# Multiplying the normalised rows with gamma on GpSimd instead of VectorE, in the last stage of a graph layer with a mixture of experts

## The chip, the cores and the metric

The kernel runs on one core of a Trainium2 chip. The core has TensorE (PE, matrix products), VectorE (DVE), ScalarE (ACT) and GpSimd (POOL), a SyncE (SP) that here only issues DMAs, and 16 DMA engines that all of them share. The metric is the device time of one execution in microseconds (us); the kernel before took 932.11 us, the median of three runs from 931.54 to 932.84.

## The reference

There are 128 graphs of 128 nodes with 128 features, so 16384 rows. A layer norm, the product with each graph's adjacency and a two-layer network with an RMS norm are added to x. Then comes the mixture of experts, whose last line is what the change is about:

```python
x = x + gnn(layernorm(x), adj, ...)
x = x + ffn(layernorm(x), ...)

# the end of ffn, on u = layernorm(x); u is [128, 128, 128]:
moe = sum over the 2 chosen of 16 experts of weight * (relu(u @ w1[e] + b1[e]) @ w2[e] + b2[e])
y = u + moe
mu, var = mean(y), var(y)                              # over the 128 features
return (y - mu) / sqrt(var + 1e-5) * gamma + beta      # gamma, beta: [128]
```

## The kernel before

The work has three stages that follow one another. In the first, the graphs are handled in 32 groups of four (`GB` = 4, `NG` = 32); it ends with every row written twice, once for each of its two experts, into a table in HBM, by GpSimd's indirect DMAs (line 393). In the second, 143 tiles of 256 rows are read from that table, go through their expert and are scattered into the table `combined` (line 406). VectorE also adds beta to the kept x rows `xs` in this stage, so that beta is not needed later.

The last stage, `post_step`, runs over the 32 groups again. For group g, a tile of 128 nodes (partitions) by 4 graphs by 128 features, it does this:

- SP loads the two experts' rows of the group from `combined` (line 338, 512 KB) into one of three buffers `moe`.
- PE adds the two with identity matrices into a PSUM bank `y_ps` (lines 618 and 619) and signals `p_y`.
- DVE computes the statistics of each graph's rows from PSUM (`bn_stats`, line 1048, four instructions) and gathers them into mean and variance (`bn_aggr`, line 1063, four instructions).
- ACT takes the square root (line 759, `sd`), DVE the reciprocal (line 1034, `rs`) and the product of minus mean and `rs` (line 1039, `nb`, 4 numbers in each partition).
- ACT normalises the four graphs' rows from PSUM into `n3` (line 752, four instructions) and signals `p_n`.
- DVE multiplies with gamma, `g3 = n3 * gamma` (line 1054, one instruction of 128x512), signals `p_g`, and adds the kept rows, `o3 = g3 + xs` (line 1071, 128x512), which signals `p_o`.
- SP stores `o3` (line 344, 256 KB).

Every engine works through its own list in the order that the code writes down, and semaphores such as `p_n` order the engines against one another. The list is a software pipeline: in step t, DVE does `rs` and `nb` of group t-1, `bn_stats` of group t, `g3` of group t-2, `bn_aggr` of group t, and `o3` of group t-2; ACT does `n3` of group t-1 and then `sd` of group t; SP issues the load of group t+2 and then the store of group t-3. `pipeline` unrolls the first and last steps and puts 21 in between into a loop (7 turns of 3). The buffers `n3`, `g3`, `o3`, `moe` and the banks are rings of three. In the trace the buffers have the names of the memory that they lie in: `work` is `n3`, `xn` is `g3`, `agg` is `o3`, `bank` is `y_ps`.

GpSimd has nothing to do in the last stage; its last instructions are the scatters of the second.

Of the kernel before, what the change touches and what calls it, by code (L numbers as in the profile page):

```python
# [4 lines left out]
P = 128  # L5
NB = 128
GB = 4
NG = NB // GB
D = 128
# [14 lines left out]
RING = 3  # L24
# [5 lines left out]
def gnn_moe(nc, x, adj_t, eps, w1, b1, rms_w, w2, b2, gate_w, gate_b, w_exp, b2_exp, gamma, beta, out):  # L30
    fp32, bf16, i32, u32 = mybir.dt.float32, mybir.dt.bfloat16, mybir.dt.int32, mybir.dt.uint32
    ALU, ACT, AX = mybir.AluOpType, mybir.ActivationFunctionType, mybir.AxisListType
# [8 lines left out]
    with ctx:  # L41
        def sb(name, shape, dt=fp32):
            return ctx.enter_context(nc.sbuf_tensor(name, shape, dt))

        def sem(name):
            return ctx.enter_context(nc.semaphore(name))
# [42 lines left out]
        gamma_sb = sb("gamma_sb", [P, D])  # L89
# [55 lines left out]
        n3 = room[:, 0:RING * GB * D].rearrange("p (k j d) -> p k j d", k=RING, j=GB)  # L145
        g3 = xn
# [10 lines left out]
        late_in = sem("late_in")  # L157
# [82 lines left out]
        p_n = sem("p_n")  # L240
        p_g = sem("p_g")
        p_o = sem("p_o")
# [4 lines left out]
        def count(i, n, per=1, each=RING):  # L247
            return per * n if i is None else i * (per * each) + per * n

        def has(i, g, n=NG):  # L250
            return i is not None or 0 <= g < n

        def pipeline(eng, step, first, lead, turns, last, each=RING):
            for t in range(first, lead):
                step(None, t)
            with eng.Fori(0, turns) as i:
                for k in range(each):
                    step(i, lead + k)
            for t in range(lead + turns * each, last):
                step(None, t)  # L260
# [6 lines left out]
        P3 = (-2, 7, (NG - 2 - 7) // RING, NG + 3)  # L267
# [82 lines left out]
        @block.gpsimd  # L350
        def _(pool):
            nc.gpsimd.memset(ident[:], 0.0).then_inc(ini, 1)
            nc.gpsimd.memset(ln_eps[:], LN_EPS).then_inc(made, 1)
            nc.gpsimd.memset(ln_eps4[:], 4 * LN_EPS).then_inc(made, 1)
            nc.gpsimd.memset(rms_eps[:], RMS_EPS).then_inc(made, 1)
            nc.gpsimd.memset(ones_f[:], 1.0).then_inc(made, 1)
            pool.wait_ge(ini, 1)
            nc.gpsimd.affine_select(out=ident[:], in_=ident[:], compare_op=ALU.not_equal, fill=1.0, base=0,
                                    pattern=[[-1, P]], channel_multiplier=1).then_inc(made, 1)
            nc.gpsimd.memset(ones_b[:], 1.0).then_inc(made, 1)  # L360

            nc.gpsimd.memset(before[:], 1.0).then_inc(ini2, 1)
            nc.gpsimd.memset(upto[:], 1.0).then_inc(ini2, 1)
            nc.gpsimd.memset(rows[:], 0.0).then_inc(ini2, 1)
            nc.gpsimd.memset(pad[:], 0.0).then_inc(ini2, 1)
            nc.gpsimd.memset(carry[:, 0], 0.0).then_inc(made2, 1)
            nc.gpsimd.iota(iota_e[:], pattern=[[1, E]], base=0, channel_multiplier=0).then_inc(made2, 1)
            nc.gpsimd.iota(base_i[:], pattern=[[CAP, E]], base=0, channel_multiplier=0).then_inc(made2, 1)
            nc.gpsimd.iota(iota_ti[:], pattern=[[P, 2]], base=0, channel_multiplier=1).then_inc(made2, 1)
            pool.wait_ge(ini2, 4)  # L370
            nc.gpsimd.affine_select(out=before[:], in_=before[:], compare_op=ALU.is_gt, fill=0.0, base=0,
                                    pattern=[[1, P]], channel_multiplier=-1).then_inc(made2, 1)
            nc.gpsimd.affine_select(out=upto[:], in_=upto[:], compare_op=ALU.is_ge, fill=0.0, base=0,
                                    pattern=[[1, E], [-1, E]], channel_multiplier=0).then_inc(made2, 1)
            for k in range(RING):
                nc.gpsimd.iota(rows[:, k, :, :, D:D + 1].bitcast(i32).rearrange("p b c o -> p (b c) o"),
                               pattern=[[1, GB * TOPK], [1, 1]], base=(k - RING) * GB * TOPK,
                               channel_multiplier=NB * TOPK).then_inc(made2, 1)
            nc.gpsimd.iota(pad[:, :, D:D + 1].bitcast(i32), pattern=[[0, TH], [0, 1]], base=SKIP,
                           channel_multiplier=0).then_inc(made2, 1)  # L380
            nc.gpsimd.memset(hot[:], 0.0).then_inc(made2, 1)
            pool.wait_ge(made2, N_MADE2)

            def step(i, t):
                g = t - 3
                if has(i, g):
                    k = g % RING
                    pool.wait_ge(slot_done, count(i, g + 1))
                    pool.wait_ge(dest_done, count(i, g + 1))
                    pool.wait_ge(gap_done, count(i, g + 1))  # L390
                    pool.nop(nofuse=True)
                    for n in range(GB * TOPK):
                        nc.gpsimd.indirect_dma_start(  # L393
                            dispatched, bass.IndirectOffsetOnAxis(slot_i[:, k, n:n + 1], 0),
                            rows[:, k, n // TOPK, n % TOPK, :], None).then_inc(scattered[k], 16)

            pipeline(pool, step, *P1)

            def tile_step(i, t):
                n = t - 1  # L400
                if has(i, n, NT):
                    k = n % RING2
                    pool.wait_ge(t_out, count(i, n + 1, 1, RING2))
                    pool.nop(nofuse=True)
                    for a in range(TH):
                        nc.gpsimd.indirect_dma_start(  # L406
                            combined, bass.IndirectOffsetOnAxis(tdest[:, k, a:a + 1], 0),
                            tout[:, k, a, :], None, bounds_check=TOK * TOPK - 1, oob_is_err=False)\
                            .then_inc(t_scat[k], 16)

            pipeline(pool, tile_step, *P2, RING2)

        @block.tensor
        def _(pe):
# [350 lines left out]
        def _(dve):  # L765
# [263 lines left out]
            def post_step(i, t):  # L1029
                g = t - 1  # L1030
                if has(i, g):
                    k = g % RING
                    dve.wait_ge(p_sd, count(i, g + 1))
                    nc.vector.reciprocal(rs[:, 0, k], sd[:, 0, k, :]).then_inc(p_rs, 1)
                g = t - 1
                if has(i, g):
                    k = g % RING
                    dve.wait_ge(p_rs, count(i, g + 1))
                    nc.vector.scalar_tensor_tensor(out=nb[:, 0, k], in0=mv[:, 0, k, :, 0], scalar=-1.0,  # L1039
                                                   in1=rs[:, 0, k], op0=ALU.mult, op1=ALU.mult)\  # L1040
                        .then_inc(p_nb, 1)
                g = t
                if has(i, g):
                    k = g % RING
                    dve.wait_ge(p_y, count(i, g + 1))
                    dve.nop(nofuse=True)
                    for j in range(GB):
                        last = nc.vector.bn_stats(bn[:, 0, k, j, :], y_ps[k][:, j * D:(j + 1) * D])  # L1048
                    last.then_inc(p_bn, 1)
                g = t - 2  # L1050
                if has(i, g):
                    k = g % RING
                    dve.wait_ge(p_n, count(i, g + 1))
                    nc.vector.tensor_tensor(g3[:, k], n3[:, k],
                                            gamma_sb[:, :].unsqueeze(1).broadcast_to([P, GB, D]), ALU.mult)\
                        .then_inc(p_g, 1)
                g = t
                if has(i, g):
                    k = g % RING
                    dve.wait_ge(p_bn, count(i, g + 1))  # L1060
                    dve.nop(nofuse=True)
                    for j in range(GB):
                        last = nc.vector.bn_aggr(mv[:, 0, k, j, :], bn[:, 0, k, j, :])
                    last.then_inc(p_mv, 1)
                g = t - 2
                if has(i, g):
                    k = g % RING
                    if g >= RING:
                        dve.wait_ge(stored[k], count(i, g // RING, 16, 1))
                    dve.wait_ge(p_g, count(i, g + 1))  # L1070
                    nc.vector.tensor_tensor(o3[:, k], g3[:, k], xs[:, bass.ds(count(i, g, GB), GB), :], ALU.add)\  # L1071
                        .then_inc(p_o, 1)

            pipeline(dve, post_step, *P3)


# [29 lines left out]
```

## Time and profile before

| what | value |
|---|---|
| median of the runs | 932.11 us |
| the profiled execution: its own time | 933.07 us |
| its span in the profile | 930.6 us |
| PE busy | 822.5 us (88%) |
| DVE busy | 660.2 us (71%) |
| ACT busy | 550.2 us (59%) |
| POOL busy | 540.5 us (58%) |

The shares are averages over three stages with different limits. The last stage begins when the first load of `moe` is issued, at 833.00 us, and lasts to the end of the span; there POOL is idle, and DVE is the engine that is busy nearly all the time. The span is 2.47 us shorter than the execution's own time.

### The profile page before, as it was taken

How to read it: one execution, taken by the hardware profiler on the slowest of the kernel's cores; microseconds unless marked ns; L12 is line 12 of the kernel's file. 1: busy time of each engine (PE TensorE's matmuls, PEld its weight loads, DVE VectorE, ACT ScalarE, POOL GpSimd, SP SyncE). 2: the span in 40 equal slices, each digit the busy share in tenths (PEclk: the TensorE clock that was granted, in tenths of full speed). 3: DMA queues.
4: the chain of work that ended last, by engine and by line, in shares of the span. 5: the costliest groups of instructions: out<-in, count | busy, mean ns of one | idle time of the engine just before them, and what ended most of it. 6: DMA issues, size and time to landing. Idle time of an engine off the chain costs nothing.

```text
span 930.6 us, 22024 instructions
## 1 busy us (share of the span) xinstructions
PE 822.5 (88%) x4959; PEld 600.9 (65%) x4960; DVE 660.2 (71%) x3186; ACT 550.2 (59%) x1233; POOL 540.5 (58%) x568
## 2 busy tenths in 40 slices
PE   4899999999999999982499999999999999918774
PEld 3577777777777777772377778777777777702221
DVE  3778888888888888775166666666655666507998
ACT  2699999999999999871144333333333333305665
POOL 2006666666666666667377777777777777750000
PEclk9999999999999999995699999999999999958998
DMA  4212323222222221113677877777767777517986
GB/s 142 69 49 90 93 90 92 89 88 77 80 87 89 89 77 46 46 48 113 167 216 216 220 212 219 200 201 206 209 195 195 205 198 207 161 55 233 291 291 215
DMA packets 99155, 136.51 MB, mean 147 GB/s; under 512 B 16883, under 2 KB 55948, under 8 KB 99116
## 3 DMA queue, kind: packets, MB, share of 16 engines
q1 hardware_dynamic: 59126, 63.06, 25.3%
q10 hardware_dynamic: 22646, 38.88, 14.1%
q0 software_dynamic: 17344, 34.13, 10.7%
q8 instruction: 15, 0.25, 0.1%
q14 instruction: 24, 0.20, 0.1%
HBM read 91.21 MB, written 46.74 MB: 148 GB/s over the span
## 4 chain that ended last, share of the span: by engine, by line
PE 53%; issue 15%; POOL 11%; DMA 9%; DVE 9%; ACT 1%; POOLq 1%; DVEq 0%; SPq 0%; ACTq 0%
PE bank L441 12%; PE bank L435 12%; POOL combined L406 8%; DMA combined<-tout,tdest 8%; PE bank L599 5%; PE bank L584 4%; PE bank L524 3%; PE bank L499 3%; POOL dispatched L393 3%; PE bank L531 3%; PE bank L540 3%; DVE bn L1048 3%; PE bank L491 2%; DVE agg L1071 1%; DVE tout L1021 1%
## 5 line engine op out<-in xcount | busy, mean ns | idle before, releaser
L393 POOL DMA_INDIRECT dispatched<-rows,slot_i x256 | 253.0, 988 | 189.6 <-DVE slot_i L919 116.9
L406 POOL DMA_INDIRECT combined<-tout,tdest x286 | 281.5, 984 | 101.0 <-issue 76.2
L722 ACT ACTIVATE hid<-bank,wts 128x256 f32<-128x256 f32 x286 | 119.8, 470 | 252.1 <-PE bank L584 248.0
L599 PE MATMUL bank<-wts,hid 128*128 128x128 f32 x1144 | 165.6, 288 | 0.0
L584 PE MATMUL bank<-tut,wts 128*128 128x256 f32 x572 | 151.6, 388 | 10.6 <-DVE tut L997 8.9
L599 PEld LDWEIGHTS bank<-wts,hid 128*128 128x128 f32 x1144 | 138.4, 191 | 17.1
L441 PE MATMUL bank<-w_sb,work 128*128 128x128 f32 x1024 | 129.6, 280 | 0.0
L441 PEld LDWEIGHTS bank<-w_sb,work 128*128 128x128 f32 x1024 | 120.7, 194 | 7.7 <-issue 7.7
L435 PE MATMUL bank<-agg,w_sb 128*128 128x512 f32 x256 | 125.2, 612 | 0.0
L584 PEld LDWEIGHTS bank<-tut,wts 128*128 128x128 f32 x572 | 98.5, 192 | 23.7 <-DVE tut L997 11.2
L1021 DVE SCALAR_TENSOR_TENSOR tout<-bank,gate,tin 128x128 f32<-128x128 f32 x286 | 87.1, 347 | 33.9 <-PE bank L599 32.6
L1016 DVE COPY tdest<-tin 128x2 int32<-128x2 int32 x143 | 27.8, 194 | 92.6 <-DMA combined<-tout,tdest 92.4
L927 DVE SCALAR_TENSOR_TENSOR work<-bank,b_sb,rms_b 128x512 f32<-128x512 f32 x128 | 87.4, 744 | 0.8 <-PE bank L435 0.5
L704 ACT ACTIVATE work<-work,rms_sb 128x512 f32<-128x512 f32 x128 | 81.9, 710 | 0.4
L618 PE MATMUL bank<-moe,ident 128*128 128x512 f32 x64 | 37.4, 667 | 40.4 <-DMA moe<-combined 39.1
L997 DVE COPY tut<-bank 128x256 f32<-128x256 f32 x143 | 59.3, 415 | 19.1 <-PE bank L573 19.1
L670 ACT ACTIVATE rows<-xs,nb,rs 128x256 f32 (+1 forms) x128 | 66.4, 589 | 10.7 <-issue 7.9
L573 PE MATMUL bank<-ident,tin 128*128 128x128 f32 x286 | 55.4, 276 | 16.9 <-DMA tin<-dispatched 16.9
L435 PEld LDWEIGHTS bank<-agg,w_sb 128*128 128x128 f32 x256 | 43.8, 191 | 31.1 <-issue 31.1
L820 DVE BATCH_NORM_STATS2 bn<-xs 128x6 f32 (+1 forms) x256 | 55.5, 280 | 9.9 <-DMA xs<-in_x 6.5
L752 ACT ACTIVATE work<-bank,nb,rs 128x128 f32<-128x128 f32 x128 | 48.1, 456 | 20.6 <-DVE nb L1039 20.6
L683 ACT ACTIVATE xn<-xs,nb,rs 128x128 f32 (+1 forms) x128 | 52.3, 479 | 8.0 <-DVE nb L839 7.7
(147 smaller groups left out, 1181.8 us busy)
## 6 DMA issues: line engine op xcount, KB each, us to landing
wts<-in_w_exp ACTq DMA_DIRECT2D x143, 257.0 KB
tin<-dispatched SPq DMA_DIRECT2D x143, 132.0 KB
moe<-combined SPq DMA_DIRECT2D x32, 512.0 KB, 4.5
xs<-in_x SPq DMA_DIRECT2D x32, 256.0 KB, 2.8
adj_sb<-in_adj_t SPq DMA_DIRECT2D x32, 256.0 KB, 3.2
out<-agg SPq DMA_DIRECT2D x32, 256.0 KB, 3.1
combined<-tout,tdest POOLq DMA_INDIRECT x286
dispatched<-rows,slot_i POOLq DMA_INDIRECT x256
```

Of the source, the lines that this page charges most:

```text
L393: nc.gpsimd.indirect_dma_start(dispatched, bass.IndirectOffsetOnAxis(slot_i[:, k, n:n + 1], 0), rows[:, k, n // TOPK, n % TOPK, :], None). ...
L406: nc.gpsimd.indirect_dma_start(combined, bass.IndirectOffsetOnAxis(tdest[:, k, a:a + 1], 0), tout[:, k, a, :], None, bounds_check=TOK * TO ...
L435: nc.tensor.matmul(h_ps[c][:, :], w1_sb[:, c * P:(c + 1) * P], agg[:, t % RING], start=True, stop=True).then_inc(h_done, 1)
L441: last = nc.tensor.matmul(out_ps[:, j * D:(j + 1) * D], work[:, g % RING, c, j * P:(j + 1) * P], w2_sb[:, c, :], start=False, stop=(j == G ...
L584: last = nc.tensor.matmul(hid_ps[n % 2][:, c * TILE:(c + 1) * TILE], wts[:, k, c * P:(c + 1) * P], tut[:, n % 2, :], start=True, stop=True)
L599: last = nc.tensor.matmul(exp_ps[n % 2][:, a * D:(a + 1) * D], hid[:, n % 2, c, a * P:(a + 1) * P], wts[:, k, F + c * D:F + (c + 1) * D], ...
L670: last = nc.scalar.activation(rows[:, k, j, :, 0:D], xs[:, bass.ds(count(i, g, GB) + j, 1), :].broadcast_to([P, TOPK, D]), ACT.Identity, b ...
L704: nc.scalar.activation(z, z, ACT.Silu, scale=rms_sb[:, c:c + 1]).then_inc(s_done, 1)
L722: last = nc.scalar.activation(hid[:, n % 2, c, :], hid_ps[n % 2][:, c * TILE:(c + 1) * TILE], ACT.Relu, bias=wts[:, k, F + FC * D + c:F + ...
L927: nc.vector.scalar_tensor_tensor(out=work[:, k, c, :], in0=h_ps[c][:, :], scalar=b1_sb[:, c:c + 1], in1=rms_b[:, k], op0=ALU.add, op1=ALU. ...
L997: nc.vector.tensor_copy(tut[:, n % 2, :], tut_ps[n % 2][:, 0:TILE]).then_inc(t_ut, 1)
L1021: last = nc.vector.scalar_tensor_tensor(out=tout[:, k, a, :], in0=exp_ps[n % 2][:, a * D:(a + 1) * D], scalar=gate[:, n % 2, a:a + 1], in1 ...
```

## The change

The multiplication with gamma leaves VectorE's list and goes into GpSimd's, as a `post_step` of its own behind the scatters of the second stage. It is the same instruction on the same buffers and still signals `p_g`. GpSimd waits once for the load of gamma (`late_in`), then for each group for `p_n`, and from the fourth group on for `p_o` of the group that used the `g3` buffer three groups earlier. ACT, SP and PE keep their lists.

```diff
             pipeline(pool, tile_step, *P2, RING2)
+            pool.wait_ge(late_in, 16 * 3)
+
+            def post_step(i, t):
+                g = t - 1
+                if has(i, g):
+                    k = g % RING
+                    pool.wait_ge(p_n, count(i, g + 1))
+                    if g >= RING:
+                        pool.wait_ge(p_o, count(i, g - RING + 1))
+                    nc.gpsimd.tensor_tensor(g3[:, k], n3[:, k],
+                                            gamma_sb[:, :].unsqueeze(1).broadcast_to([P, GB, D]), ALU.mult)\
+                        .then_inc(p_g, 1)
+
+            pipeline(pool, post_step, *P3)
...
                     for j in range(GB):
                         last = nc.vector.bn_stats(bn[:, 0, k, j, :], y_ps[k][:, j * D:(j + 1) * D])
                     last.then_inc(p_bn, 1)
-                g = t - 2
-                if has(i, g):
-                    k = g % RING
-                    dve.wait_ge(p_n, count(i, g + 1))
-                    nc.vector.tensor_tensor(g3[:, k], n3[:, k],
-                                            gamma_sb[:, :].unsqueeze(1).broadcast_to([P, GB, D]), ALU.mult)\
-                        .then_inc(p_g, 1)
```

VectorE's list before, at one of the last steps behind the loop (`xn` is `g3`, `agg` is `o3`):

```order
L1034 RECIPROCAL rs<-sd 128x4 [waits p_sd]
L1039 SCALAR_TENSOR_TENSOR nb<-mv,rs 128x4 [waits p_rs]
L1048 BN_STATS bn<-bank 128x6 [waits p_y]
L1048 BN_STATS bn<-bank 128x6 x3
L1054 TENSOR_TENSOR xn<-work,gamma_sb 128x512 [waits p_n]
L1063 BN_AGGR mv<-bn 128x2 [waits p_bn]
L1063 BN_AGGR mv<-bn 128x2 x3
L1071 TENSOR_TENSOR agg<-xn,xs 128x512 [waits p_g,stored1]
```

The same step of VectorE's list now, with the changed kernel's line numbers:

```order
L1048 RECIPROCAL rs<-sd 128x4 [waits p_sd]
L1053 SCALAR_TENSOR_TENSOR nb<-mv,rs 128x4 [waits p_rs]
L1062 BN_STATS bn<-bank 128x6 [waits p_y]
L1062 BN_STATS bn<-bank 128x6 x3
L1070 BN_AGGR mv<-bn 128x2 [waits p_bn]
L1070 BN_AGGR mv<-bn 128x2 x3
L1078 TENSOR_TENSOR agg<-xn,xs 128x512 [waits p_g,stored1]
```

One instruction is gone from between the statistics and their gathering; `bn_aggr` now stands right behind the `bn_stats` whose result it waits for, and `p_g` in front of `o3` now comes from another engine.

GpSimd's list now, from its last scatter into the loop of the last stage:

```order
L406 DMA combined<-tout,tdest 32768x128
L421 TENSOR_TENSOR xn<-work,gamma_sb 128x512 [waits p_n,late_in]
L421 TENSOR_TENSOR xn<-work,gamma_sb 128x512 [waits p_n] x2
L421 TENSOR_TENSOR xn<-work,gamma_sb 128x512 [waits p_o,p_n] x3
L256 UNCONDITIONAL_BRANCH
L256 ISA
L420 REGISTER_ALU [waits p_n]
L421 TENSOR_TENSOR xn<-work,gamma_sb 128x512 [waits p_o]
```

All 32 multiplications stand behind the last scatter, each behind its own wait for `n3`; before, the list ended with that scatter.

## Rows read from the trace of the kernel before

**Rows 1.** Windows of the last stage: length; busy PE, PEld, DVE, ACT, POOL; clock, DMA share.
```profile
845.37:924.86 79.49, 56.72 (x116) 19.27 (x114) 78.39 (x360) 54.05 (x150) 0.00 (x0) 1.00 0.85 278
855.56:912.14 56.58, 41.35 (x85) 14.22 (x84) 55.78 (x253) 37.84 (x105) 0.00 (x0) 1.00 0.90 292
```
**Rows 2.** Timeline of one step: start us, duration us, engine, line, operation [idle before].
```profile
866.19 0.16 DVE L1039 SCALAR_TENSOR_TENSOR nb<-mv,rs 128x4 f32<-128x4 f32 x1
...
866.36 0.89 DVE L1048 BATCH_NORM_STATS2 bn<-bank 128x6 f32<-128x128 f32 x4
866.45 1.50 ACT L752 ACTIVATE work<-bank,nb,rs 128x128 f32<-128x128 f32 x4 [0.67 <-DVE nb L1039]
...
867.16 0.67 DVE L1054 TENSOR_TENSOR xn<-work,gamma_sb 128x512 f32<-128x512 f32 x1
867.76 0.37 DVE L1063 BATCH_NORM_AGGREGATE mv<-bn 128x2 f32<-128x6 f32 x4
868.08 0.69 DVE L1071 TENSOR_TENSOR agg<-xn,xs 128x512 f32<-128x512 f32 x1
868.16 0.30 ACT L759 ACTIVATE sd<-mv,ln_eps 128x4 f32<-128x4 f32 x1 [0.21 <-DVE mv L1063]
868.69 0.17 DVE L1034 RECIPROCAL rs<-sd 128x4 f32<-128x4 f32 x1
...
868.89 0.16 DVE L1039 SCALAR_TENSOR_TENSOR nb<-mv,rs 128x4 f32<-128x4 f32 x1
```
**Rows 3.** Chain of waits: start us, us, what ended last there; a stretch through a load.
```profile
869.55 5.38 DMA moe<-combined
...
875.05 1.12 PE bank L618 x2
...
877.14 0.89 DVE bn L1048 x4
```
**Rows 4.** DMA issues on the page: size, and median us to landing.
```profile
moe<-combined SPq DMA_DIRECT2D x32, 512.0 KB, 4.5
```
**Rows 5.** Timeline of the stage's first step, in which no gamma is due yet.
```profile
840.53 0.89 DVE L1048 BATCH_NORM_STATS2 bn<-bank 128x6 f32<-128x128 f32 x4 [22.41 <-issue]
841.53 0.38 DVE L1063 BATCH_NORM_AGGREGATE mv<-bn 128x2 f32<-128x6 f32 x4
```
**Rows 6.** Timeline in the first stage, DVE beside POOL, at four places.
```profile
100.84 0.68 DVE L897 TENSOR_TENSOR adj_sb<-adj_sb,eps_ident 128x512 f32<-128x512 f32 x1
100.96 1.39 POOL L393 DMA_INDIRECT dispatched<-rows,slot_i  x1 [0.30 <-issue]
...
113.19 0.96 POOL L393 DMA_INDIRECT dispatched<-rows,slot_i  x1 [0.30 <-issue]
113.20 0.72 DVE L897 TENSOR_TENSOR adj_sb<-adj_sb,eps_ident 128x512 f32<-128x512 f32 x1
...
115.62 0.17 DVE L919 CAST slot_i<-slot_f 128x8 int32<-128x8 f32 x1
116.60 0.96 POOL L393 DMA_INDIRECT dispatched<-rows,slot_i  x1 [2.45 <-DVE slot_i L919]
...
260.06 0.69 DVE L897 TENSOR_TENSOR adj_sb<-adj_sb,eps_ident 128x512 f32<-128x512 f32 x1
260.27 1.31 POOL L393 DMA_INDIRECT dispatched<-rows,slot_i  x1 [0.30 <-issue]
```
**Rows 7.** POOL's groups by shape: count, busy us, mean ns, idle before.
```profile
L364 POOL MEMSET rows<- 128x3168 f32 x1 | 2.7, 2729 | 0.0
L373 POOL TENSOR_SCALAR_AFFINE_SELECT upto<-upto 128x256 f32<-128x256 f32 x1 | 0.5, 501 | 0.0
...
L358 POOL TENSOR_SCALAR_AFFINE_SELECT ident<-ident 128x128 f32<-128x128 f32 x1 | 0.3, 284 | 0.1
```
**Rows 8.** Chain of waits: the end of the kernel, the last group.
```profile
924.86 0.17 DVE nb L1039
...
926.64 0.70 DVE xn L1054
```

## The prediction

> **What bounds the kernel now.** I read the stages first. Only the last one is touched, and there VectorE is busy 78.39 of 79.49 us, while GpSimd does nothing [rows 1]. That window runs from `nb` of group 1 to `nb` of group 31, 30 steps, so a step takes 2.65 us on average; inside the loop it takes 868.89 - 866.19 = 2.70 us, from one `nb` to the next [rows 2]. The timeline shows what a step is: VectorE goes through `nb`, `bn_stats`, the gamma product, `bn_aggr`, `o3`, `rs` without a gap worth naming, and ScalarE waits 0.67 us for `nb` before it may normalise [rows 2]. Then I read the chain of waits, to see what stands right behind VectorE. It leaves VectorE once in a while for a load: issued at 869.55, used by TensorE at 875.05, and the statistics that it feeds start at 877.14, only a moment after TensorE is through [rows 3]. The 16 DMA engines are at 0.90 in the loop [rows 1]. So VectorE sets the pace, with the loads close behind.
>
> **What the change removes.** VectorE loses one instruction of 0.67 us in each step, but not all of that. The product fills the time in which `bn_aggr` waits for the statistics: from the start of `bn_stats` to that of `bn_aggr` it is 867.76 - 866.36 = 1.40 us with the product in between [rows 2], and 1.00 us in the first step, where there is none [rows 5]. The saving is 0.40 us, and VectorE's list would take 2.70 - 0.40 = 2.30 us for a step.
>
> **What is late next, if nothing hinders the two engines.** Three other bounds stand close. ScalarE's round: `nb` to the end of `n3` takes 866.45 + 1.50 - 866.19 = 1.76, `sd` 0.30, `rs` to `nb` 0.20 [rows 2], 2.26 us and some 0.05 for hand-overs. The DMA engines: 0.90 of 2.69 us (56.58 over 21 steps) [rows 1] would be full at 2.42 us. The load's round: SP issues it behind the store of an earlier group, 0.78 us after that group's `o3` has ended at 868.77 [rows 2, 3]; to TensorE's start it takes 5.50, to `bn_stats` 2.09 [rows 3], and from there to the end of `o3` 1.00 + (868.08 - 867.76) + 0.69 = 2.01 [rows 2, 5]. That is 10.38 us, and it spans four steps (the load of group g stands behind the store of g-6 in SP's list, whose `o3` lies in VectorE's step g-4): 2.60 us a step with this slow load, 2.35 with the median landing of 4.5 [rows 4]. Unhindered, a step would lie between 2.35 and 2.60; I take 2.5, which is 30 x (2.65 - 2.5) = 4.5 us saved. It is not 30 x 0.67.
>
> **What it adds.** The last stage of this trace has no arithmetic on GpSimd, so its price has to be bounded. Below: the affine select, one input, takes 284 ns for 128 elements and 501 for 256 [rows 7], 1.70 ns each, so 0.94 us for 512. Above: a second input as one more pass at the memset's 2729 / 3168 = 0.86 ns adds 0.44, so 1.38. I take 1.15, between the two. Alone this would fit: `n3` is ready at 1.76 behind its `nb`, and `o3` of that group stands in VectorE's list in the step after the next `bn_aggr`, so GpSimd has nearly two microseconds.
>
> The Trainium skill has a measured price for such an instruction (GPSIMD Engine Reference, section Elementwise — side-by-side cycle accounting): 4497 ns for an addition of two inputs of 2048 elements. In proportion that is an estimate of 1.12 us for 512, and the forecast below would come out 0.9 us lower by it; no run here shows it yet.
>
> **What the two engines do to each other.** This is the term that decides. In the first stage VectorE has a product with both inputs in SBUF (line 897, 0.68 us), and GpSimd issues indirect DMAs beside it. Where a DMA begins 0.12 us after that product, it takes 1.39 us in place of 0.96: it is held until the product is over, less 0.13 us of its own start. Where it begins 0.21 us after it, with 0.48 us left, it takes 1.31: 0.35 longer, again what is left less 0.13. These are two of 17 such pairs, all alike. And where the DMA comes first, by 0.01 us, the DMA keeps its 0.96 and the product takes 0.72 [rows 6]. That is no sharing in proportion. The one that comes second stands until the first is done, in both directions.
>
> After the change VectorE has two instructions per step with both inputs in SBUF: `o3`, 0.69 us, and `nb`, 0.16 us but on ScalarE's round. What a product on GpSimd does to them no row shows. The ends are nothing, and all of its 1.15 us; the nearest rows are those of line 897, and I take all of it. Counted from `nb` of one step, with the 0.40 us gone: `o3` starts at 868.08 - 866.19 - 0.40 = 1.49 and ends at 2.18; `n3` ends at 1.76 and GpSimd wants to start; the next `nb` is due 0.81 after `o3` has begun, at 2.30 [rows 2]. So GpSimd arrives during `o3` and stands until 2.18, takes the memory before `nb` comes, and keeps it for 1.15 - 0.13 + some 0.05 for the hand-over, until 3.25. Only then comes `nb`, and `n3`, the next product and everything else hang on it. The waiting `nb` has `bn_stats`, `bn_aggr` and `o3` queued behind it on VectorE, and ScalarE waits for it too. The step is 3.25 us.
>
> The Trainium skill has this as a rule (SBUF — State Buffer, section Who interferes with whom): a VectorE instruction with two SBUF inputs and a GpSimd instruction that reads SBUF take a shared port in turn, the second waiting for the whole of the first. The same section says that a `tensor_tensor` was not seen to hold up GpSimd's DMAs; by that, nothing of this trace would have warned of the wait, and the sum would be the unhindered 928.3. The trace differs from this second part, by 0.43 us [rows 6], and the measurement decides.
>
> **The sum.** 30 steps of 3.25 are 97.5 us where 79.5 were, +18.0. At the end, from `n3` of the last group on, a product of 0.70 us that began within 0.03 of ScalarE's end [rows 8] becomes one of 1.15 that starts some 0.25 later (between nothing and 0.51, below): +0.7. Together +18.7. The profiled execution took 933.07 (span 930.6 and 2.47 around it), 0.96 above the median of the runs; it would take 951.8, and the median 950.8. With GpSimd at 0.94 the step is 3.04 and the time 932.1 + 11.7 + 0.5 = 944.3; at 1.38 it is 3.48, and 932.1 + 24.9 + 0.9 = 957.9. The forecast's own range, with a little for the hand-overs, is 943 to 960.
>
> **Rivals.** *GpSimd comes too late to get in front.* If its start lies more than 2.30 - 1.76 = 0.54 us behind `n3`, `nb` goes first, and the product then runs beside `bn_stats` and `bn_aggr`, which have one SBUF input or none, and is over before `o3`. For it: in the first stage a DMA of GpSimd starts 0.81 us after the VectorE result that it waits for (115.79 to 116.60). Against it: 0.30 of these is the gap that stands before every such DMA, also without a wait [rows 6]; 0.51 is left, and a plain product has fewer preparations. The step is then the unhindered one: 932.1 - 4.5 + 0.7 = 928.3, between 923.8 (2.35) and 931.3 (2.60). The same time follows if a product on GpSimd and a two-input instruction on VectorE simply don't meet, against rows 6. Both together: 0.20, of which 0.03 ends within the bound of no change.
>
> *The gain is eaten by the loads, or the two engines share rather than block.* Then `nb` is held for no more than its own length, `o3` and the product stretch each other by some 0.3, and VectorE's list takes about 2.6, as the load's round does: 932.1 - 1.5 + 0.7 = 931.3. For it: the DMA engines at 0.90 [rows 1]. Against it: the stretch by exactly the remaining time [rows 6]. 0.08.
>
> *The forecast*, 0.72: slower by 12 to 28 us.
>
> **Chances.** What a measurement of this kernel can tell from no change is about 0.2%, 1.9 us. Faster by more: 0.17. Within: 0.03 + 0.06 = 0.09. Slower: 0.72 and the rest of the second rival, 0.74. The range that should hold the time 8 times in 10 leaves out the faster half of the first rival and the slow end: 928 to 960.
>
> **What would show it.** Right: steps of about 3.2 us, `nb` beginning or ending with GpSimd's product instead of 0.2 us behind `rs`, GpSimd's product beginning where `o3` ends, and the chain running `o3`, GpSimd, `nb`, `n3`; the DMA share in the loop falling to about 0.90 x 2.69 / 3.25 = 0.75; `bn_aggr` 1.0 us behind the start of `bn_stats`. The wait is mis-sized if only GpSimd's duration differs. Wrong: `nb` still 2.3 to 2.6 us after the one before and 0.16 long, with GpSimd's product lying beside `bn_stats`; then the DMA share would be near 1 and TensorE's wait for loads the last to end.

## The result, and the profile after

The changed kernel takes 950.7 us (median of 8 runs, 949.66 to 952.55), the kernel before 932.63 in the same session (8 runs). The ratio is 1.019, with a 95% interval of 1.0177 to 1.0203: 1.9% slower. The forecast was 950.8.

The groups of the last stage, by shape (count, busy us, mean ns, idle time before):

```profile
L421 POOL TENSOR_TENSOR xn<-work,gamma_sb 128x512 f32<-128x512 f32 x32 | 42.8, 1337 | 67.0 <-ACT work L766 67.0
...
L1053 DVE SCALAR_TENSOR_TENSOR nb<-mv,rs 128x4 f32<-128x4 f32 x32 | 31.0, 968 | 1.1
...
L1078 DVE TENSOR_TENSOR agg<-xn,xs 128x512 f32<-128x512 f32 x32 | 21.9, 683 | 2.7 <-POOL xn L421 2.3
```

`nb` works on four numbers in each partition. It took 0.16 us [rows 2] and now takes 0.97. By the record nothing of that is a wait for a semaphore, since it stands in the duration and not in the idle time before it. `o3`, a hundred times larger, is as fast as it was. The timeline of one step (start us, duration us), which answers to [rows 2]; its last two rows are cut by the end of the window:

```profile
855.21 0.88 DVE L1062 BATCH_NORM_STATS2 bn<-bank 128x6 f32<-128x128 f32 x4
855.38 1.51 ACT L766 ACTIVATE work<-bank,nb,rs 128x128 f32<-128x128 f32 x4 [1.31 <-issue]
856.20 0.38 DVE L1070 BATCH_NORM_AGGREGATE mv<-bn 128x2 f32<-128x6 f32 x4
856.49 0.66 DVE L1078 TENSOR_TENSOR agg<-xn,xs 128x512 f32<-128x512 f32 x1
856.76 0.30 ACT L773 ACTIVATE sd<-mv,ln_eps 128x4 f32<-128x4 f32 x1
...
856.96 1.31 POOL L421 TENSOR_TENSOR xn<-work,gamma_sb 128x512 f32<-128x512 f32 x1 [1.69 <-ACT work L766]
857.10 0.18 DVE L1048 RECIPROCAL rs<-sd 128x4 f32<-128x4 f32 x1
...
857.31 0.98 DVE L1053 SCALAR_TENSOR_TENSOR nb<-mv,rs 128x4 f32<-128x4 f32 x1
...
858.22 0.48 DVE L1062 BATCH_NORM_STATS2 bn<-bank 128x6 f32<-128x128 f32 x2
858.38 0.46 ACT L766 ACTIVATE work<-bank,nb,rs 128x128 f32<-128x128 f32 x1 [1.31 <-issue]
```

GpSimd's product ends at 856.96 + 1.31 = 858.27; `nb` was issued at 857.31 and ends at 858.29, in the same moment; ScalarE goes on at 858.38. The step is `n3` (1.51 and 0.09 before it), 0.07 until GpSimd starts, its 1.31, and 0.02: 3.00 us. In the loop it is a little more, up to 3.17. VectorE's list is shorter, as it should be (`bn_aggr` starts 0.99 us after `bn_stats`), but VectorE stands in the middle of it. The chain of waits (start us, us, what ended last there) doesn't name GpSimd for this; here is another step, inside the loop:

```profile
878.95 0.06 DVE nb L1053
879.01 0.05 issue
879.08 0.82 issue
879.90 0.89 DVE bn L1062 x4
```

The time for which `nb` stands appears there as 0.82 us of "issue", that is, of waiting for nothing that the profile shows.

The end of the program is the other difference. These are the rows for the line in which the engines meet at the end: the time from which GpSimd's queue drains, and the moment at which SP, having seen the last store land, comes there. First the kernel before, then the changed one (operation, min/median/max ns, first and last start us):

```profile
L41 POOLq DRAIN  x1: 18927/18927/18927, 819.3 to 819.3; - x1
...
L41 SPq COMPARE_BRANCH  x1: 37/37/37, 930.2 to 930.2; - x1
```

```profile
L41 POOLq DRAIN  x1: 7767/7767/7767, 940.3 to 940.3; - x1
...
L41 SPq COMPARE_BRANCH  x1: 38/38/38, 944.5 to 944.5; - x1
```

Before, the drain was over at 838.2, long before the end. Now it is over at 948.1, and the last store at 944.5: GpSimd has no more work, but the program waits 3.6 us for it. In both kernels the drain ends some 6.45 us after GpSimd's last instruction (the last product ends at 940.36 + 1.26 = 941.62).

The two spans, 930.6 and 948.3 us, differ by 17.7. From the end of `nb` of group 1 to that of group 31 it was 925.02 - 845.53 = 79.49 us, and is now 938.69 - 846.02 = 92.67: 13.2 us, 3.09 a step. From there to the end of the last `o3` it is 0.6 more, and from there to the end of the span 5.9 in place of 2.47, so 3.4 more. The remaining 0.5 lies ahead of the end of `nb` of group 1; 0.3 of it is there already when the stage's first `bn_stats` starts (840.53 us before [rows 5], 840.87 now).

### The profile page after: what moved, and what is told of

Read it like the earlier page. It is cut to its first block, busy times and chain, and to the rows that moved or that the text cites. A ratio compares the mean times of both kernels' runs of the same rounds, so it can differ in the third digit from the quotient of the medians.

```text
span 948.3 us, 22083 instructions
## 1 busy us (share of the span) xinstructions
PE 822.4 (87%) x4959; PEld 601.0 (63%) x4960; DVE 668.7 (71%) x3154; ACT 547.2 (58%) x1233; POOL 585.6 (62%) x600
## 4 chain that ended last, share of the span: by engine, by line
PE 54%; issue 15%; DMA 9%; POOL 8%; DVE 8%; ACT 3%; POOLq 1%; DVEq 0%; SPq 0%; ACTq 0%
PE bank L455 12%; PE bank L449 12%; DMA combined<-tout,tdest 8%; POOL combined L406 6%; PE bank L613 5%; PE bank L598 5%; PE bank L538 3%; PE bank L513 3%; PE bank L554 3%; PE bank L545 3%; DVE bn L1062 2%; PE bank L505 2%; PE bank L522 2%; DVE tout L1035 1%; DVE agg L1078 1%
## 5 line engine op out<-in xcount | busy, mean ns | idle before, releaser
L421 POOL TENSOR_TENSOR xn<-work,gamma_sb 128x512 f32<-128x512 f32 x32 | 42.8, 1337 | 67.0 <-ACT work L766 67.0
```

## The experiments

**Is it the two inputs of `nb`?** In e1, mean and variance go to a free PSUM bank, so `nb` has only one input in SBUF; `sd` reads the variance there too. Everything on GpSimd stays. Between the lines shown, others are left out:

```diff
+        mv3 = bank[3][:, 0:RING * GB * 2].rearrange("p (k j o) -> p k j o", k=RING, j=GB)
...
-                    nc.vector.scalar_tensor_tensor(out=nb[:, 0, k], in0=mv[:, 0, k, :, 0], scalar=-1.0,
+                    nc.vector.scalar_tensor_tensor(out=nb[:, 0, k], in0=mv3[:, k, :, 0], scalar=-1.0,
...
-                        last = nc.vector.bn_aggr(mv[:, 0, k, j, :], bn[:, 0, k, j, :])
+                        last = nc.vector.bn_aggr(mv3[:, k, j, :], bn[:, 0, k, j, :])
```

> The changed kernel, but bn_aggr writes mean and variance into a free PSUM bank, so that nb (line 1053) has one input in SBUF and one in PSUM; sd reads the variance there. GpSimd's products stay as they are. Theory (nb stands because both of its inputs are in SBUF while GpSimd reads SBUF): nb is back at about 0.17 us in place of 0.98, a step at 2.4 to 2.6 us in place of 3.09, the time at 950.7 - 30 x 0.6 = about 933 us; what is left above an unhindered 928 is the end of the program. Rival (the step is long because n3, GpSimd and o3 follow each other through semaphores, and nb's 0.98 only records a late operand): nb and the step stay as they are, 950 us.

It took 935.96 us (before in the same session 933.43; ratio 1.0022, 1.0006 to 1.0038), 15 us less than the changed kernel. Its rows by shape:

```profile
L422 POOL TENSOR_TENSOR xn<-work,gamma_sb 128x512 f32<-128x512 f32 x32 | 45.0, 1406 | 50.2 <-ACT work L767 50.2
...
L1063 DVE BATCH_NORM_STATS2 bn<-bank 128x6 f32<-128x128 f32 x128 | 28.6, 285 | 29.8 <-issue 22.5 <-PE bank L634 7.1
L1079 DVE TENSOR_TENSOR agg<-xn,xs 128x512 f32<-128x512 f32 x32 | 24.9, 777 | 2.6 <-POOL xn L422 2.3
...
L1054 DVE SCALAR_TENSOR_TENSOR nb<-bank,rs 128x4 f32<-128x4 f32 x32 | 5.2, 161 | 1.1
```

`nb` is back at 0.16 us beside the same products; the data chain through GpSimd is as it was. So it is the second input in SBUF that makes it stand. The steps are 2.62 us on average, a little more than the expected 2.4 to 2.6, and the time is 3 us above the expected 933. The average hides two kinds of step. Most take between 2.15 and 2.53 us, and there VectorE's shorter list shows. Five take 3.8 to 5.0, and there VectorE waits for TensorE (7.1 us in the whole stage). In four of them TensorE had waited 1.10 to 1.26 us for a load, and `o3`, which still has both inputs in SBUF, then begins behind a GpSimd product and stands too: one that began at 859.73, beside a product from 859.20 to 860.46, took 1.28 us in place of 0.69. The fifth is TensorE's clock: behind 2.24 us without work its granted clock averaged 0.57 from 870 to 874 us, so it was mostly at the lower of its two levels, 1.2 GHz, and its products for one group took 3.4 us in place of 2.0. With the PSUM bank `nb` is free, but `o3` is free only as long as it comes first.

**Is it who comes first?** In e2 GpSimd starts the product of a group only when `nb` of the next group is done:

```diff
                     pool.wait_ge(p_n, count(i, g + 1))
+                    pool.wait_ge(p_nb, count(i, min(g + 2, NG) if i is None else g + 2))
```

> The changed kernel with one more wait: GpSimd begins the product of group g only when nb of group g+1 is done. Theory (blocking, decided by who comes first): nb is never held, the product lies beside bn_stats and bn_aggr, step 2.4 to 2.6 us, time about 933 us, faster than the changed kernel although GpSimd waits longer. Rival (the length of the way n3, GpSimd, o3 sets the step): a later start makes it longer, 951 us or more.

935.94 us (ratio 1.0021, 1.0007 to 1.0035). One more wait, and 15 us less. A step of it:

```profile
881.12 0.16 DVE L1054 SCALAR_TENSOR_TENSOR nb<-mv,rs 128x4 f32<-128x4 f32 x1
...
881.29 0.89 DVE L1063 BATCH_NORM_STATS2 bn<-bank 128x6 f32<-128x128 f32 x4
881.37 1.51 ACT L767 ACTIVATE work<-bank,nb,rs 128x128 f32<-128x128 f32 x4 [0.95 <-DVE nb L1054]
881.44 1.27 POOL L422 TENSOR_TENSOR xn<-work,gamma_sb 128x512 f32<-128x512 f32 x1 [1.36 <-DVE nb L1054]
...
882.28 0.38 DVE L1071 BATCH_NORM_AGGREGATE mv<-bn 128x2 f32<-128x6 f32 x4
...
882.88 0.69 DVE L1079 TENSOR_TENSOR agg<-xn,xs 128x512 f32<-128x512 f32 x1 [0.22 <-POOL xn L422]
```

The product lies beside `bn_stats` and `bn_aggr`, takes 1.27 us, and disturbs neither. VectorE now waits some 0.27 us a step for it before `o3` (0.22 in this one); the steps are 2.57 us, the 2.30 of VectorE's list and that wait. The time is again 3 us above the expected 933.

**Does it need the data chain at all?** e3 and e9 are the kernel before, with VectorE doing all its products, and GpSimd doing additional work that nobody reads: a product of the same size in e3, a fill with zeros in e9.

```diff
+                    pool.wait_ge(p_n, count(i, g + 1))
...
+                    # e3
+                    nc.gpsimd.tensor_tensor(scratch[:], xs[:, bass.ds(count(i, g, GB), GB), :],
+                                            gamma_sb[:, :].unsqueeze(1).broadcast_to([P, GB, D]), ALU.mult)
...
+                    # e9, scratch [P, 1536]
+                    nc.gpsimd.memset(scratch[:], 0.0)
```

> The kernel before, VectorE with all its products, and beside it GpSimd multiplies rows of xs with gamma into a buffer that nothing reads, once per group, started by the same p_n. Theory (blocking): the product starts 0.07 us behind n3, at 1.83 us after nb began, just before o3 (1.89); o3 stands until 1.83 + 1.27 = 3.10, ends at 3.79, and the next nb follows 0.12 later: steps of 3.9 us in place of 2.65, +37 us, and +3.5 us at the end of the program: about 973 us. Rival (only the data chain through GpSimd costs): nothing waits for the result, the steps stay at 2.65, about 936 us with the end of the program.

> As e3 (the kernel before with GpSimd working on a buffer that nothing reads, once per group), but GpSimd only writes: it fills 128x1536 with zeros, an estimated 1.37 us from 2729 ns for 3168, about as long as a product. Theory (only GpSimd's reading stands against a VectorE instruction with two SBUF inputs): nb stays at 0.16, steps of 2.65, and the drain at the end makes 938 us. Rival (any GpSimd instruction does): held as in e3, steps of 3.4, 960 us.

e3: 960.89 us (ratio 1.0296, 1.0267 to 1.0325). e9: 936.39 (932.68 before; ratio 1.004, 1.0027 to 1.0054). A step of e3, then one of e9:

```profile
881.43 0.69 DVE L1087 TENSOR_TENSOR agg<-xn,xs 128x512 f32<-128x512 f32 x1
...
881.58 1.66 POOL L423 TENSOR_TENSOR scratch<-xs,gamma_sb 128x512 f32<-128x512 f32 x1 [1.79 <-ACT work L768]
...
882.04 0.17 DVE L1050 RECIPROCAL rs<-sd 128x4 f32<-128x4 f32 x1
882.24 1.02 DVE L1055 SCALAR_TENSOR_TENSOR nb<-mv,rs 128x4 f32<-128x4 f32 x1
...
883.19 0.88 DVE L1064 BATCH_NORM_STATS2 bn<-bank 128x6 f32<-128x128 f32 x4
```

```profile
880.96 0.69 DVE L1086 TENSOR_TENSOR agg<-xn,xs 128x512 f32<-128x512 f32 x1
880.98 1.38 POOL L424 MEMSET scratch<- 128x1536 f32 x1 [1.31 <-ACT work L767]
...
881.57 0.17 DVE L1049 RECIPROCAL rs<-sd 128x4 f32<-128x4 f32 x1
881.77 0.16 DVE L1054 SCALAR_TENSOR_TENSOR nb<-mv,rs 128x4 f32<-128x4 f32 x1
```

No data goes from GpSimd to anyone in e3, and still `nb` stands until 883.26, when the product ends at 883.24. The product itself, beginning 0.15 us after `o3` with 0.54 left, takes 1.66 in place of some 1.26: 0.40 more, what is left less 0.13, as line 897 and the DMAs had it [rows 6]. In e9 the fill takes 1.38 us, lies across `o3` and `nb`, and neither notices. So of these two it is the instruction that reads SBUF that holds `nb`. The Trainium skill says the same (SBUF — State Buffer, section Who interferes with whom: contention with a GpSimd instruction that reads SBUF, not with one that only writes), and both runs agree (`nb` at 1.02 and at 0.16 us). My 973 for e3 was too much: I had the product come just ahead of `o3`, but behind a held `nb` it comes a little earlier, 1.62 us after `nb`'s end (879.81 to 881.43) where it was 1.73 [rows 2], and the product comes second and stands behind it. The steps are 3.44 us, not 3.9.

**The end.** e4 is the kernel before with one tiny instruction for GpSimd behind the last `o3`. e5 is the changed kernel with the last three products back on VectorE.

```diff
+            pool.wait_ge(p_o, NG)                                       # e4
+            nc.gpsimd.memset(scratch[:], 0.0).then_inc(p_x, 1)          # scratch [P, 1]
```
```diff
-                if has(i, g):                                           # e5, GpSimd
+                if has(i, g, NG - 3):
...
+                if i is None and NG - 3 <= g < NG:                      # e5, VectorE, behind bn_stats
+                    dve.wait_ge(p_n, g + 1)
+                    nc.vector.tensor_tensor(g3[:, k], n3[:, k], ..., ALU.mult).then_inc(p_g, 1)
```

> The kernel before with one more instruction: GpSimd sets one number per partition to zero when the last o3 is done. Theory (GpSimd's drain at the end of the program lasts 6.45 us after its last instruction and is now on the path): the memset ends about 928.3 us into the span, the drain 6.45 later, and the span ends near 934.9 in place of 930.6: 936.9 us. Rival (the 3.4 us more at the end of the changed kernel are the last store's): no change, 932.6 us.

> The changed kernel, but the products of the last three groups (29 to 31) are VectorE's again, so that GpSimd is through some 10 us before the end. Theory (GpSimd's drain of 6.45 us at the end of the program is on the path of the changed kernel and can be covered): 3.4 us less at the end, two steps without a held nb (0.9), and 0.6 less behind the last n3: 950.7 - 4.9 = 945.8 us. Rival (the end belongs to the last store): only 1.5 less, 949.2 us.

e4 took 938.28 us (933.43 before; ratio 1.0051, 1.0036 to 1.0067): a memset of one number per partition costs 4.9 us, where 4.3 was expected. e5 took 945.82 us; the expectation was 945.8. The rows of line 41 again, e4 and then e5:

```profile
L41 POOLq DRAIN  x1: 6587/6587/6587, 929.7 to 929.7; - x1
L41 SPq COMPARE_BRANCH  x1: 38/38/38, 931.8 to 931.8; - x1
```

```profile
L41 POOLq DRAIN  x1: 7823/7823/7823, 932.9 to 932.9; - x1
...
L41 SPq COMPARE_BRANCH  x1: 38/38/38, 944.2 to 944.2; - x1
```

In e4 the drain ends at 936.3, 6.45 us after the memset (929.76 + 0.10), and 4.5 after the last store was seen. In e5 it is over at 940.7 and hidden.

**Versions that could beat both.** e6 is e2, and e7 is e1, each with the last three products on VectorE. e10 is e7, and e12 is e6, with SP's stores one step later, so that a load stands behind the store of the group seven before it, not six, and so behind the wait for an `o3` that is a step older. e8 and e11 are controls: the kernel before with the PSUM bank of e1, and with the later stores.

```diff
-                g = t - 3                      # SP: the store
+                g = t - 4
...
-            pipeline(sp, post_step, *P3)
+            pipeline(sp, post_step, *P3[:3], NG + 4)
```

> The later start of GpSimd (as in e2) together with the last three products on VectorE (as in e5). If both terms are as found, 935.9 - 3.7 of drain - 0.6 behind the last n3 = 931.6 us, 0.2% under the kernel before. If the drain can't be covered: 936 us.

> Mean and variance in PSUM (as in e1) together with the last three products on VectorE. Theory: 936.0 - 3.7 - 0.6 = 931.7 us, with VectorE now waiting for TensorE and loads in some steps (7 us in e1). If the drain can't be covered: 936 us.

> e7, and SP issues each store one step later, so that the load of a later group no longer stands behind the wait for o3 of the same step. Theory (with nb free, steps of 2.6 us are set by the round of the loads through SP's list): steps fall to about 2.45, where the DMA engines are full, 30 x 0.15 = 4.5 us less than e7: 927 us, faster than both kernels. Rival (the DMA engines themselves, or VectorE's list with o3 stretched, set the 2.6): the same as e7, 931.7 us.

> The kernel before (all products on VectorE, GpSimd idle) with mean and variance in PSUM as in e1. Control for e1, e7 and e10: if the gain there comes from nb no longer standing behind GpSimd, nothing changes here, 933.7 us, within 0.2%. If writing or reading these numbers in PSUM were itself faster, the time would fall by some us.

> The kernel before with SP's stores one step later, as in e10. Theory (there VectorE's list sets 2.65 us a step and the loads are just behind it): no change beyond 0.3%, 931 to 934 us. Rival (the loads' round sets the pace of the kernel before as well): 30 x 0.1 to 0.2 less, 928 to 930 us, and e10's gain would not need GpSimd.

> e6 with the stores one step later. In e6 VectorE waits 0.27 us a step for GpSimd before o3, so its list of 2.30 + 0.27 = 2.57 sets the step, not the loads. Theory: no gain over e6, 930 us. Rival (the loads set e6's 2.58): as e10, 926 to 927 us.

| kernel | us | before there | ratio and interval | us a step |
|---|---|---|---|---|
| e6, late start, last three on VectorE | 930.16 | 933.95 | 0.9968 (0.9956 to 0.998) | 2.58 |
| e7, PSUM, last three on VectorE | 932.35 | 933.95 | 0.9983 (0.9973 to 0.9994) | 2.62 |
| e10, e7 with later stores | 926.55 | 933.95 | 0.9922 (0.9909 to 0.9935) | 2.45 |
| e12, e6 with later stores | 930.03 | 932.68 | 0.9968 (0.9956 to 0.9979) | 2.57 |
| e8, before with PSUM | 933.03 | 932.68 | 1.0009 (0.9999 to 1.0019) | 2.65 |
| e11, before with later stores | 932.97 | 932.68 | 1.0 (0.9988 to 1.0012) | 2.65 |

Against its expectation e6 is 1.4 us lower; the others are within 0.7 of theirs. The controls don't move, so neither the PSUM bank nor the later stores are worth anything by themselves. In e12 VectorE's list with its wait for GpSimd sets 2.57, and freer loads don't help. In e7 `nb` is free, VectorE's list is short, and the loads are what is left; there the same edit, e10, is worth 5.8 us. In the trace VectorE's wait for TensorE falls from 5.9 to 1.8 us, and the 32 `o3` together from 25.7 to 23.0 us, since fewer of them come behind a product. The window from 860 to 910 us, first the changed kernel, then e10 (busy PE, PEld, DVE, ACT, POOL; clock, DMA share, GB/s):

```profile
860.00:910.00 50.00, 32.02 (x65) 11.07 (x66) 47.50 (x178) 27.13 (x81) 21.65 (x17) 1.00 0.80 254
```

```profile
860.00:910.00 50.00, 39.16 (x82) 13.58 (x81) 44.73 (x221) 33.81 (x102) 30.12 (x21) 1.00 0.96 316
```

If the load's round no longer hinders, the DMA engines at 0.96 leave little beyond e10: full, they would allow some 2.35 us a step (an estimate, 0.96 x 2.45). It is the fastest of all that was run, 0.8% under the kernel before.

## Why the prediction was right

**VectorE saves 0.40 us a step, not 0.67.** Right: 1.40 us from `bn_stats` to `bn_aggr` became 0.99. And in e1, where `nb` is free, the steps in which nothing is late take 2.15 us outside the loop and 2.28 to 2.40 inside it, around the 2.30 of the forecast.

**`nb` stands until GpSimd's product is done.** Right, but [rows 6] show only half of what I read from them. The 17 DMAs that begin 0.08 to 0.21 us behind VectorE's product, and last longer by what is left of it less 0.13, show that GpSimd stands behind VectorE. The forecast needs the other direction, VectorE behind GpSimd, and there I misread: the product that began 0.01 us behind a DMA took 0.72 us and ended at 113.92, while the DMA ran until 114.15. It was 0.04 longer and did not stand until the DMA was done. Elsewhere in the trace of before a product that began in the middle of a DMA took its usual 0.68:

```profile
247.06 0.95 POOL L393 DMA_INDIRECT dispatched<-rows,slot_i  x1 [0.30 <-issue]
247.67 0.68 DVE L897 TENSOR_TENSOR adj_sb<-adj_sb,eps_ident 128x512 f32<-128x512 f32 x1
```

So no row that I read showed VectorE standing behind anything of GpSimd's. `nb` at 0.97 us shows it for a product, and so does an `o3` of 1.28 in e1. That a product holds VectorE where a DMA of GpSimd's did not could not be had from the rows of before; by them alone it is luck that it came out so. The experiments then separate the parts: e1 takes away the second input in SBUF, e2 the order of arrival, e3 the data chain, e9 the reading.

**A step of 3.25 us.** Too long by 0.16, which is 4.8 us in 30 steps. Three terms differ, and they partly cancel. The product alone takes 1.26 (the last one, undisturbed), not 1.15: 0.11 more. I let it stand behind `o3` until 2.18 us after the start of `nb`, which is 2.02 after its end, counting from a step in which `nb` is short. Behind a held `nb` the list runs a little earlier: `bn_stats` starts 0.07 before `nb`'s recorded end (858.22 and 858.29), `o3` starts 1.20 after it (855.29 to 856.49) and is over 1.86 after it, only 0.19 into the product. So `o3` costs the product 0.05 us, and with 0.07 for the start that is 0.12 where I had 0.29 (0.42 of standing, less 0.13): 0.17 less. And I put a hand-over of 0.05 and `nb`'s own 0.16 behind the product, where the record has `nb` end 0.02 after it: 0.19 less. The step is `n3`, the product and the end of `nb` one behind the other: 3.25 + 0.11 - 0.17 - 0.19 = 3.00, and with the longer steps of the loop 3.09 on average.

**The end, +0.7 us.** The product was right (0.6), but the drain was missed: 3.4 us more. The trace of before had it, as a drain that ended at 838.2, when nothing waited for it. I read the end of VectorE's chain and not what each engine does at the end of its list.

**The signs.** `nb` ends with the product, the step is 3.09 and `bn_aggr` comes 0.99 us behind `bn_stats`, as forecast. Two signs did not come as written: GpSimd's product begins 0.19 us before `o3` ends and not where it ends, and the chain of waits doesn't run through GpSimd inside the loop, as shown above.

So the sum of 18.7 us stands against 17.7 in the spans, with one term 4.8 too large and another 3.4 too small. The mechanism and the sign were right; that the median fell within 0.1 us of the forecast, with errors that cancel, is luck.

**The rivals.** The first, GpSimd too late to get in front, doesn't happen by itself: GpSimd starts 0.07 us after `n3`, not the up to 0.51 that I derived from a DMA's start. Its time, 928.3, was wrong too, because of the drain and the steps: e2 makes GpSimd come late, e1 takes `nb` out of its way, and both take 936. Their steps are 2.57 and 2.62, at the upper end of the 2.35 to 2.60 and just above it. So even with `nb` free the change, in the form that was tried, would have been 0.2% slower than the kernel before. The second rival, sharing, would hold `nb` for no more than its own 0.16; it was held for 0.8. What that rival says of the loads is right for e1 and e7, as e10 shows. The DMA share in the loop fell to 0.80; 0.75 was expected from the longer step.

## What to carry to other kernels

Before work moves from VectorE to GpSimd, look for the VectorE instructions with both inputs in SBUF that will lie beside it, however small they are: one on the critical round cost what was left of GpSimd's whole instruction (0.16 us became 0.97), and the cures that worked here were an input in PSUM and a later start of GpSimd's instruction. Look at which engine is last to finish its list: an instruction on GpSimd near the end of this program brought its drain of 6.45 us with it, so leave the last few pieces where they were. And after a fix look for the next bound, since most of the gain (5.8 of e10's 7.4 us) came only with the loads freed as well.

## What the runs showed that I had not expected

- GpSimd's drain ends about 6.45 us after its last instruction, whether that is an indirect DMA, a product of 1.26 us or a memset of 0.10. On the path it cost 3.4 to 4.9 us of 930.
- In the changed kernel GpSimd starts a product 0.07 us after ScalarE's last activation, where a DMA of its own took 0.81 after VectorE's result [rows 6].
- A fill by GpSimd, 1.38 us long, doesn't touch the two-input instructions of VectorE that it lies across.
- `bn_stats` begins 0.07 us before the held `nb` has ended by the record, where behind a free `nb` it begins 0.01 us after [rows 2]. That the instructions behind a held one are made ready meanwhile is how I read it; no run tests it.

Not settled: why the steps inside the loop are up to 0.17 us longer than the unrolled ones (the kernel before has this too, 2.69 against 2.55), and what sets the last 0.1 us between e10's 2.45 and a full set of DMA engines.
